# Scatters and weight loads moved across a block boundary, smaller copies of zeros, and filler products in a two-layer kernel

**Profile.** One profiled execution on the slowest core, in us unless ns is written; L12 is line 12 of the kernel. 1 busy time (PEld: TensorE's weight loads), 2 busy tenths in 40 slices (PEclk: granted clock), 3 DMA queues, 4 the chain that ended last, 5 costly groups with the idle time before them and its releaser, 6 DMA issues. The chain is left out here.

```text
span 1863.7 us, 32872 instructions
## 1 busy us (share of the span) xinstructions
PE 1708.6 (92%) x10796; PEld 1100.9 (59%) x10796; DVE 1014.7 (54%) x2357; ACT 887.6 (48%) x1877; POOL 835.6 (45%) x1295
## 2 busy tenths in 40 slices
PE   6888998999999999999999999999569999999992
PEld 4556766565567666556666654644337766667771
DVE  4547776877757786865788677886401100011014
ACT  2445454556665465675637467577322222212223
POOL 4664565432358683235858323446352211221123
PEclk9889998999999899999989999999779999999996
DMA  6655235042154404215432214050053133332126
GB/s 214 88 184 68 35 81 70 2 59 78 20 81 76 97 8 69 69 27 73 88 49 36 36 47 69 13 105 5 29 189 85 33 71 83 91 88 63 20 23 192
DMA packets 105668, 131.21 MB, mean 70 GB/s; under 512 B 15499, under 2 KB 77084, under 8 KB 105361
## 3 DMA queue, kind: packets, MB, share of 16 engines
q1 hardware_dynamic: 89104, 117.08, 29.3%
q0 software_dynamic: 14336, 11.41, 4.3%
q10 hardware_dynamic: 2064, 0.61, 0.2%
HBM read 53.96 MB, written 38.01 MB: 49 GB/s over the span
## 5 line engine op out<-in xcount | busy, mean ns | idle before, releaser
L1095 ACT ACTIVATE b_probs<-b_psum 128x512 f32<-128x512 f32 (+3 forms) x896 | 418.2, 547 | 190.3 <-PE b_psum L959 188.6
L1359 DVE TENSOR_REDUCE b_mneg<-b_psum 128x2 f32<-128x384 f32 (+5 forms) x608 | 333.2, 591 | 94.6 <-PE b_psum L946 92.4
L1458 POOL TENSOR_SCALAR_AFFINE_SELECT b_probs<-b_probs 128x512 f32<-128x512 f32 (+1 forms) x400 | 239.4, 610 | 292.9 <-ACT b_probs L1095 282.2
L946 PE MATMUL b_psum<-b_qk 96*128 96x192 bf16 (+4 forms) x1280 | 297.9, 299 | 4.2 <-DVE b_write_at L1319 1.2
L959 PE MATMUL b_psum<-b_qk 99*128 99x192 bf16 (+5 forms) x1344 | 262.9, 290 | 14.9 <-DMA b_qk<-b_mrow 11.2
L1689 POOL DMA_INDIRECT before_last_norm<-b_ye,b_ids x64 | 99.0, 1547 | 349.0 <-DMA before_last_norm<-b_ye,b_ids 191.5
L1784 ACT ACTIVATE b_hid<-b_psum,b_b 128x512 f32<-128x512 f32 (+1 forms) x136 | 90.0, 662 | 336.3 <-PE b_psum L1727 336.3
L1828 DVE TENSOR_TENSOR b_ye<-b_psum,b_b2b 128x512 f32<-128x512 f32 (+1 forms) x33 | 22.3, 675 | 388.9 <-PE b_psum L1735 388.9
L1735 PE MATMUL b_psum<-b_w,b_hid 128*128 128x256 f32 x1024 | 222.8, 379 | 0.6 <-ACT b_hid L1784 0.6
L1727 PE MATMUL b_psum<-b_xgt,b_w 128*128 128x512 f32 (+1 forms) x544 | 221.7, 567 | 0.0
L1735 PEld LDWEIGHTS b_psum<-b_w,b_hid 128*128 128x128 f32 x1024 | 193.9, 190 | 27.0 <-ACT b_hid L1784 1.0
(11 more groups left out here) (217 smaller groups left out, 2427.3 us busy)
## 6 DMA issues: line engine op xcount, KB each, us to landing
b_qk<-b_split SPq DMA_DIRECT2D x372, 128.0 KB, 5.1
b_w<-in_W SPq DMA_DIRECT2D x16, 1024.0 KB, 8.3
slot_rows<-before_last_norm SPq DMA_DIRECT2D x8, 1024.0 KB, 11.1
b_xg<-slot_rows SPq DMA_DIRECT2D x16, 512.0 KB, 9.6
before_last_norm<-b_early SPq DMA_DIRECT2D x4, 1024.0 KB, 4.9
b_o<-before_last_norm SPq DMA_DIRECT2D x4, 1024.0 KB, 5.7
before_last_norm<-b_o SPq DMA_DIRECT2D x4, 1024.0 KB, 4.4
b_rows<-before_last_norm SPq DMA_DIRECT2D x8, 512.0 KB, 7.4
```

What stands on the lines that cost most here:

```text
L946: ins = pe.matmul(out[:, i, :], q[0:KS, h, P * t:P * t + P], q[0:KS, HG + h, a:e], start=not last, stop=True, skip_group_check=True)
L1095: act.activation(probs_of((g, h2, t), a, e)[:, heads[0]:heads[-1] + 1, :], bank, ACT.Exp, scale=SCALE).then_inc(s.exp_done, 1)
L1359: dve.tensor_reduce(out, in_bank(("max",) + x[1:], heads, e - a), AX.X, ALU.max, negate=True).then_inc(s.max_read, 1)
L1458: ins = pool.affine_select(out=block, in_=block, pattern=[[0, HG], [1 if ahead else -1, z - y]], compare_op=ALU.is_ge, fill=none, base=y - ...
```

**Starting point.**

| | before |
|---|---|
| runs | 1870.25 us median (1865.85, 1870.25, 1870.53) |
| profiled execution | 1865.49 us, span 1863.7 us, mean granted TensorE clock 0.959 |
| busy share of the span | TensorE 92%, VectorE 54%, ScalarE 48%, GpSimd 45% |
| chain that ended last | TensorE 24% of the span, DMA 1%, VectorE 1% |
| copies of zeros (line 777) | 8 of 1024 KB, issued at 87.1 to 122.6 us, 11.1 us to landing |
| TensorE waits in the first 200 us | 8.4 us for `b_qk<-b_mrow`, 5.8 us for `b_qk<-b_split` |
| TensorE from 1370 to 1800 us | busy throughout |

**Task.**

```python
# windowed attention (window 64), gated FFN, linear attention, then:
x = x + causal_attention(layernorm(x)) @ Wproj
flat = layernorm(x).reshape(-1, d)                      # 4096 rows
gates = softmax(flat @ Wgate); _, top_inds = top_k(gates, 2)
pos = cumsum(mask, axis=0) * mask - 1                   # place within the expert
keep = (pos < capacity) & mask
exp_in = zeros((E, capacity, d)).at[e_flat, p_eff].set(flat[t_flat], mode='drop')
hmid = gelu(einsum('ecd,edf->ecf', exp_in, W1) + b1)
exp_out = einsum('ecf,efd->ecd', hmid, W2) + b2
out = x + zeros((N, d)).at[t_flat].add(exp_out[e_flat, p_g] * gate)
# and a layernorm over rows at the very end
```

**Patch.** The second half's row scatters join the planned GpSimd steps; only the entry scatters of the last batch stay behind. Expert 0's weights and the biases of all experts are loaded by a planned step in two freed buffers of the ring `qk`. The zeros are copied in 32 pieces behind groups 1 to 8 (before: 8 behind groups 0 and 1). Ahead of a product on a PSUM bank, if the plan has TensorE idle for over 1 us, it runs products of the identity for 60% of the idle time, counted at 0.064 us each; 100 such stand at the end of the block and 14 (fp32) before the first turn of the experts. One priority weight of the plan changes.

```diff
+LEAST_IDLE = 1.0
+FILLED = 0.6
+FILLER = 0.064
+ZERO_PIECES = 32
+WARM = 14
+LAST_WARM = 100
...
@@ arrange
+                    self.idle[x] = now - at
                     free_at[engine] = done[x] = end
...
@@ Plan.__init__
-        self.AHEAD = {("place", B - 1): 25.0, ("put", B - 1): 25.0}
+        self.AHEAD = {("put", B - 1): 20.0}
...
+        self.add(("expert",), "SP", 1.5, ("power",) + self.last_piece(self.groups - 2, 1))
         self.arrange()
...
@@ describe
-        for e in range(E_):
-            add(("zeros", e), "SP", 0.5, ("rotate", 0, 7), ("divide", e // 4, e // 2 % 2))
+        for i in range(ZERO_PIECES):
+            add(("zeros", i), "SP", 0.5, ("divide", 1 + i // 4, i // 2 % 2))
...
@@ describe_route
-            if b < B - 1 or r + 1 < len(parts):
-                for kind, ready in (("put", "spot"), ("scatter", "place"))[:1 if self.halved(b) else 2]:
-                    for k in range(TOPK):
-                        for t in tiles:
-                            add((kind, k, t, b), "POOL", 1.28, (ready, r, b))
+            for kind, ready in (("put", "spot"), ("scatter", "place"))[:1 if self.halved(b) else 2]:
+                for k in range(TOPK):
+                    for t in tiles:
+                        add((kind, k, t, b), "POOL", 1.28, (ready, r, b))
...
@@ attend_and_pass_on, sync
+                elif kind == "expert":
+                    sp.wait_ge(s.exp_done, order[("power",) + plan.last_piece(groups - 2, 1)] + 1)
+                    load_expert(sp, 0, u, moe, w1_dram, w2_dram)
+                    load_biases(sp, u, moe, b2_dram)
                 elif kind == "zeros":
                     if not b:
                         sp.wait_ge(later, LATER_COUNT)
-                    sp.dma_start(z_slots[CAP * b:CAP * (b + 1), :].rearrange("(n p) d -> p n d", p=P),
-                                 x4_dram[N:N + P, :].unsqueeze(1).broadcast_to([P, CT, D])).then_inc(s.zeros, 16)
+                    piece = E_ * CAP // ZERO_PIECES
+                    sp.dma_start(z_slots[piece * b:piece * (b + 1), :].rearrange("(n p) d -> p n d", p=P),
+                                 x4_dram[N:N + P, :].unsqueeze(1).broadcast_to([P, piece // P, D])).then_inc(s.zeros, 16)
...
@@ attend_and_pass_on, tensor
                 if x in plan.bank:
                     plan.wait_bank(pe, x, s)
+                    for n in range(int(FILLED * plan.idle[x] / FILLER) if plan.idle[x] > LEAST_IDLE else 0):
+                        pe.matmul(u.psum[:, plan.bank[x], 0:P], u.id16[:, :], u.id16[:, :], start=True, stop=True,
+                                  skip_group_check=True)
...
+            for n in range(LAST_WARM):
+                pe.matmul(u.psum[:, plan.bank["choose", 1, B - 1], 0:P], u.id16[:, :], u.id16[:, :], start=True, stop=True,
+                          skip_group_check=True)
...
@@ new function
+def load_biases(sp, u, s, b2_dram):
+    sp.dma_start(u.b2b[:, :, :].rearrange("p e d -> p (e d)"),
+                 b2_dram.rearrange("e d -> (e d)").unsqueeze(0).partition_broadcast(P)
+                 .rearrange("p o d -> p (o d)")).then_inc(s.consts_in, 16)
...
@@ experts
             sp.dma_start(u.b1[:, :], b1_dram).then_inc(s.consts_in, 16)
-            sp.dma_start(u.b2b[:, :, :].rearrange("p e d -> p (e d)"),
-                         b2_dram.rearrange("e d -> (e d)").unsqueeze(0).partition_broadcast(P)
-                         .rearrange("p o d -> p (o d)")).then_inc(s.consts_in, 16)
-            load_expert(sp, 0, u, s, w1_dram, w2_dram)
             sp.wait_ge(rows_put, 16 * TOPK * NT * B)
...
         def _(pool):
-            for k in range(TOPK):
-                for t in LAST_TILES:
-                    put_rows(pool, u, k, t, z_slots, rows_put)
             for k in range(TOPK):
...
+            for n in range(WARM):
+                pe.matmul(u.psum[:, 0, 0:P], u.id32[:, :], u.id32[:, :], start=True, stop=True, skip_group_check=True)
             turn(0)
...
@@ lasting_buffers
+    free = [(GROUPS - n) % RING for n in (3, 2)]
+    for i in free:
+        sbuf(nc, ctx, u, f"qk{i}", [P, 2 * HG, T], BF16)
+    first, second = (u[f"qk{i}"][:, :, :].rearrange("p a t -> p (a t)").bitcast(F32) for i in free)
+    half = NC * F_
+    u["w10"] = first[:, 0:half].rearrange("p (c f) -> p c f", c=NC)
+    u["w20"] = first[:, half:2 * half].rearrange("p (n d) -> p n d", d=D)
+    u["b2b"] = second[:, 0:E_ * D].rearrange("p (e d) -> p e d", d=D)
```

More of the change, by code:

```diff
@@ L101 @@
     LATE = {"PE": 0.2, "DVE": 0.14, "ACT": 0.14, "POOL": 0.1}
-    LANDING = {"load": 4.5, "spread": 2.2, "source": 4.0, "x3_in": 3.0, "x3_out": 3.0, "x4_out": 3.0, "put": 2.5, "zeros": 6.0}
+    LANDING = {"load": 4.5, "spread": 2.2, "source": 4.0, "x3_in": 3.0, "x3_out": 3.0, "x4_out": 3.0, "put": 2.5, "zeros": 6.0, "expert": 8.0}
     def takes(self, x):
@@ L148, in arrange @@
         self.bank, self.after, used = {}, {}, {}
+        self.idle = {}
         issue_of = {self.left_by(x): x for k in self.TAKEN_BY for x in self.kinds.get(k, []) if self.takes(x)}
@@ L154, in arrange @@
                 at = free_at.get(engine, 0.0)
-                best = None
+                best, at = None, free_at.get(engine, 0.0)
                 for (q,) in lists:
@@ L204 @@
     SIGNAL.update({kind: name for kind in kinds.split()})
-SINGLE = "x4 relu square r_low gated y2 stats2 residual k1_exp q_exp q_low kv_mask scatter put x3_in x3_out x4_out zeros".split()
+SINGLE = "x4 relu square r_low gated y2 stats2 residual k1_exp q_exp q_low kv_mask scatter put x3_in x3_out x4_out zeros expert".split()
 LAYER_KINDS = set(SIGNAL) | set(SINGLE)
@@ L627, with attend_and_pass_on @@
 LATER_COUNT = 16 * (len(LATER_WEIGHTS) + len(LATER_SMALL) + len(LATER_ROWS) + 3)
-def attend_and_pass_on(nc, u, s, x_dram, first_weights, later, early_in, slots_gathered, rows_put, slots_dram, z_slots, x4_dram):
+def attend_and_pass_on(nc, u, s, moe, x_dram, w1_dram, w2_dram, b2_dram, first_weights, later, early_in, slots_gathered, rows_put, slots_dram, z_slots, x4_dram):
     plan = Plan(ORDER)
@@ L1423, in _ @@
                         if not b and not k and not t:
-                            pool.wait_ge(s.zeros, 16 * E_)
+                            pool.wait_ge(s.zeros, 16 * ZERO_PIECES)
                         put_rows(pool, u, k, t, z_slots, rows_put)
@@ L1485 @@
               [(B - 1, False)] * NG)
+GROUPS = len(ORDER)
 ROUND_SEMS = (LAYER_SEMS + " back_ready pj_ready pj_read product_done added turned high_done rest_done mid_done low_done "
@@ L1549, in attention_buffers @@
         for i in range(n):
-            sbuf(nc, ctx, u, f"{name}{i}", shape, dtype)
+            if f"{name}{i}" not in u:
+                sbuf(nc, ctx, u, f"{name}{i}", shape, dtype)
         u[name] = [u[f"{name}{i}"] for i in range(n)]
@@ L1607 @@
 HALVES = 2 * B
-LAST_TILES = range(4, NT) if HALVED else range(NT)
 LAST_PARTS = ((0, BANK), (BANK, BANK + 2 * P), (BANK + 2 * P, CAP))
@@ L1869, in lasting_buffers @@
     u["psum"] = ctx.enter_context(nc.psum_tensor("b_psum", [P, 8, BANK], F32))
+    free = [(GROUPS - n) % RING for n in (3, 2)]
[6 more added lines that the diff above has]
+    u["b2b"] = second[:, 0:E_ * D].rearrange("p (e d) -> p e d", d=D)
+    u["w1"], u["w2"] = [u["w10"]], [u["w20"]]
 def layer_buffers(nc, ctx, u):
@@ L2030, in two_layers @@
             u = named(made)
-            attend_and_pass_on(nc, u, rounds, a["x"], first_weights, later, early_in, slots_gathered, rows_put, slots_dram, z_slots, x4_dram)
+            attend_and_pass_on(nc, u, rounds, moe, a["x"], a["W1"], a["W2"], a["b2"], first_weights, later, early_in, slots_gathered, rows_put, slots_dram, z_slots, x4_dram)
         with ExitStack() as layer:
@@ L2034, in two_layers @@
             for i in range(2):
-                sbuf(nc, layer, made, f"w1{i}", [P, NC, F_])
-                sbuf(nc, layer, made, f"w2{i}", [P, NF, D])
+                if i:
+                    sbuf(nc, layer, made, f"w1{i}", [P, NC, F_])
+                    sbuf(nc, layer, made, f"w2{i}", [P, NF, D])
                 sbuf(nc, layer, made, f"xg{i}", [P, CT, D])
@@ L2041, in two_layers @@
                 made[n] = [made[f"{n}{i}"] for i in range(count)]
-            sbuf(nc, layer, made, "b2b", [P, E_, D])
             sbuf(nc, layer, made, "xgt", [P, NC, CAP])
```

**After the run.** Change in run time: -0.38%.

| | before | changed |
|---|---|---|
| median of eight runs | 1869.28 us | 1861.14 us |
| lowest to highest | 1864.43 to 1870.53 | 1856.20 to 1864.00 |
| ratio, 95% interval | | 0.9962, 0.9948 to 0.9977 |
| profiled execution | 1865.49 us, span 1863.7 us | 1861.47 us, span 1859.7 us |
| mean granted clock | 0.959 | 0.975 |

The change makes the kernel faster by 0.4%, some 7 to 8 us: the way forecast, but less than half of the 18 us forecast.

What follows compares the result with a forecast made beforehand. The prediction took TensorE, busy 92% of the span, to bound the kernel. It summed 1870 - 4 (handover) - 6 (zeros) - 8 (fillers) = 1852 us, 8 in 10 between 1834 and 1866, faster by over 0.3% at 0.79.

Steps and rivals of the forecast that it cites:

- the handover: From attention block to experts: earlier row load 2.3 us and a faster first turn 1.9 us, together 4 us won.
- Moving the weight loads wins nothing: At the handover: expert 0's weight loads had landed in time before, so moving them gains 0 us.
- The scatters inside the block win 2.3 us: Handover: last eight row scatters end about 1356.2, block change takes 7.0 to 7.7 us, row load near 1363.3, not 1365.57.
- The products at the handover win 1.9 us: Products at block's end and before the first turn keep the clock up: 16 transposes take 1.75 us, not 3.61.
- Small copies of zeros give back 6 us: Attention block: small copies over eight groups relieve the queue where TensorE waited 8.4 and 5.8 us; about 6 us back.
- The fillers give back 8 us: Attention block: filling 60% of planned gaps over 1 us returns a fifth of some 38 us of lost clock, 8 us.
- The rival that the prediction named: Fillers delay ready work, a quarter of some 60 us added, no clock gain: about 1877 us; slower given 0.09.

**Why the prediction was right in its direction and wrong in its size.**

The prediction was 1852 us: 4 us from the handover, 6 from the zeros, 8 from the fillers. Measured were 1861.14 us, 7 to 8 us less than before (ratio 0.9962, 0.9948 to 0.9977).

The main cause of the outcome: small copies of zeros and filler products win 13 us, more through the copies (9.7 us alone) than through the fillers (4.9 us alone). Almost half of it is lost again because expert 0's weights and the biases, 3 MB, were put in the SyncE queue just ahead of the last 12 KB of rows that the attention block needs. With the zeros and the fillers alone the kernel took 1854.98 us (0.9930); with the whole change, but the weights issued behind those rows, 1853.36 us (0.9931). The handover, forecast to win 4 us, lost 0.6 us: from VectorE's end to the first expert product it was 27.3 us, and 26.7 before. 13 - 6 - 0.6 is near the 7 to 8 us measured.

- **"Moving the weight loads wins nothing": the step that failed.** It took the moved loads as free, because they had landed in time before. It did not ask what they stand in front of in their new place. TensorE waited 3.26 us for the rows behind them and came back at the half clock; issued behind those rows they gave about 6 us (0.9962 to 0.9931, with intervals of 0.9948 to 0.9977 and 0.9917 to 0.9946). Of queues the Trainium skill says, in "DMA: Bandwidth & Descriptors", section "Queues, rings and completion order", that on each DMA engine descriptors are consumed in ring order; this trace agrees: 12 KB issued at 1285.36 were awaited until 1291.05, and with the loads behind them they were there in time.
- **"The scatters inside the block win 2.3 us": wrong.** The prediction took 7.0 to 7.7 us for the block change (from the last work of one block to the first issue in the next), a length read from VectorE's end, and put it behind the last scatter. But the block change follows the last scatter and not VectorE: before, it was over 8.81 us after the last scatter in the block (1343.66 + 1.00 to 1353.47), and with only the fillers added it was again 8.81 us, though VectorE's end stood 8.60 instead of 7.00 us ahead. With the eight scatters moved in it took 9.46 us, so the load of expert 0's rows (the row load) came 19.8 us after VectorE's end, and 19.1 before. Moved alone, with the weights still loaded behind the block change, the scatters made the kernel 9.7 us slower (1.0052), because the row load then stood behind 3 MB and landed in 11.28 us. With the weights loaded earlier as well it was 3.7 us slower (1.0020). So the scatters can only be moved together with the weights, whose landing their 10 us had covered, and even then they won nothing.
- **"The products at the handover win 1.9 us": wrong in its price.** The turn did take 1.9 instead of 3.61 us. But the products at the block's end kept nothing up: 14.91 idle us later TensorE came back at the half clock (0.50). The 14 products ahead of the turn lasted 5.71 us at it, past the landing of the rows, so from row load to first expert product 7.48 us are left of 7.60. In the changed kernel without any filler product it was 7.70 us, so these products won some 0.2 us. Fewer of them were not tried.
- **"Small copies of zeros give back 6 us": right in kind, too small, and read from one wrong wait.** Alone they gave 9.7 us (0.9948, 0.9930 to 0.9967). The prediction counted two waits, 8.4 us for spread rows and 5.8 us for split rows. The first did go: TensorE had waited 6.94 us for 12 KB behind 4 MB, and with small copies 0.3 us at most. The second stood ahead of 80 us, before the first copy of zeros was issued at 87.1, and did not go (8.2 us with small copies). Together they fell from 14.2 to 8.5 us; that the forecast of 6 us is near this is in part luck, and where the other 4 of the 9.7 us come from is not shown. The clock is at most a small part: it rose from 0.81 to 0.89 over 80 to 125 us and fell from 0.89 to 0.85 over 0 to 80, and its mean over all runs was 0.959 against 0.958.
- **"The fillers give back 8 us": right in kind, too large.** Alone they gave 4.9 us (0.9974, 0.9962 to 0.9987). The accounts of TensorE up to VectorE's end show where the clock's gain goes in the changed kernel: its own products took 1229 us (1267.4 busy less 38.3 of fillers), 22 less than the 1251 before; idle time fell from 95 to 74 us; but the fillers took 38 us (35.6 in the gaps, 2.7 at the end). 22 + 21 - 38 is the 5 us by which the block ended earlier. The shorter products are the fillers' doing: with the fillers alone they took 1233 us, with the small copies alone 1253. The fillers ran in more time than was idle, at some 75 ns each, and not always in an idle gap. In "TensorE: Matmul & The Clock Gate", section "HAM oscillation — how this bites in real kernels", the Trainium skill describes waits for transfers after which matmuls start at the slow clock each time; the wait of 3.26 us in the changed kernel did the same (granted clock 1.00 over 1286 to 1288, 0.50 over 1291 to 1293).

The rival that the prediction named, fillers ahead of ready work, did not come about as a loss: without any filler product the changed kernel took 1867.55 us (0.9991), with them 1861.14. The loss came from the same SyncE queue in which the prediction had seen the copies of zeros stand ahead of loads, and where it did not ask the same of the weights.

Open: the new planned order was not run by itself. With the weights behind the rows, the whole change is no faster than its zeros and fillers alone (0.9931 and 0.9930), though the moved scatters with such weights cost 3.7 us, so the new order or the products at the handover may win about as much; that is not shown. Some 3 us of the moved scatters' cost have no row. One profiled execution may lie anywhere in its kernel's spread (1861.58 to 1872.13 us for the changed kernel without fillers), so leads read between two traces locate a loss, and only the repeated runs size it.

**What to carry to other kernels.**

Before a large transfer is issued earlier, list what small transfers follow it in the same queue: 3 MB ahead of 12 KB cost 6 us here, and 4 MB of zeros ahead of such rows were the same fault. A chain of slow issues may be hiding another transfer's landing; when it is moved, that transfer must be moved too. Read the price of a block change from the engine that it follows: here the last scatter, 8.8 us, and not VectorE, 7.0 us. Judge parts of a combined change one by one: here half of it was worth more than the whole.

**What the runs showed of the hardware.**

- The change of blocks was over 8.81 us after the last indirect scatter had left GpSimd in four kernels (the one before, with fillers, with small copies, with both), while VectorE's end stood 7.00 or 8.60 us ahead. With eight more scatters at the end of the block it was 9.46 or 9.47 us in five kernels (the changed one, the same without fillers or with late weights, and the scatters moved alone and with the weights). What the 0.65 us more come from is not shown.
- 12 KB of rows that TensorE needs, issued behind four copies of 1 MB, made it wait 6.94 us; behind two loads of 1 MB and a broadcast of 1 MB, 3.26 us.
- The mean granted clock over all runs was 0.958 before, 0.959 with small copies alone, 0.971 with fillers alone and 0.974 in the changed kernel.
- 128x128 bf16 identity products, 100 in a row, took 7.25 us at the block's end, and 475 in the gaps 35.6 us; 14 fp32 ones (28 instructions in the trace) 5.71 us at the half clock.
